# Reordering the vector work where the filter stage ends and the expert stage of batch 0 begins

### Which function is being tuned?

```python
    h = _layernorm(x, axis=-1) * (1 + ca) + sa
    x = x + ga * _L0_attn_ref(h, ...)
    h = _layernorm(x, axis=-1) * (1 + cb) + sb
    x = x + gb * _L0_ffn_ref(h, ...)

    # routing, inside _L0_ffn_ref
    scores = jax.nn.sigmoid(logits)
    sfc = scores + e_score_correction_bias[None, :]
    group_scores = sfc.reshape(T, N_GROUP, gs).max(axis=-1)
    _, gidx = jax.lax.top_k(group_scores, TOPK_GROUP)
...
    _, topk_idx = jax.lax.top_k(masked, TOP_K)
    tw = jnp.take_along_axis(scores, topk_idx, axis=1)
    tw = tw / (tw.sum(-1, keepdims=True) + 1e-20)
...
        o = jax.nn.silu(g) * u @ dn.T
```

### Which lines change?

VectorE does the acts of units 2 and 3 of batch 0 ahead of the residual and the tile statistics of batch 3 and the guess and first Newton step of the late norm; the other two Newton steps and `second_shift` stand behind the act of unit 4. The pieces of the late norm on ScalarE, its turns and the logits on TensorE, the low parts on GpSimd and the scores on ScalarE stand one unit later. Of the routing, the first two pieces stand together and the last is split in two (`route_chosen`, `route_weights`), so there are five steps as before; batch 1's start one unit later, those of batches 2 and 3 start where they did. For batch 0 the sum of the routing weights is written to and read from PSUM.

```diff
-NORMED_AT = ((0, 4), (0, 4), (0, 5), (0, 6), (0, 7), (0, 8))
-TURNED_AT = ((0, 5), (0, 8), (0, 10))
-SCALED_AT = ((0, 5), (0, 8), (0, 10))
-LOGITS_AT = ((0, 6), (0, 9), (0, 11))
-SCORES_AT = ((0, 6), (0, 9), (0, 11))
-ROUTE_AT = ((0, 7), (1, 1), (1, 8))
+NORMED_AT = ((0, 5), (0, 5), (0, 6), (0, 7), (0, 8), (0, 9))
+TURNED_AT = ((0, 6), (0, 9), (0, 11))
+SCALED_AT = ((0, 6), (0, 9), (0, 11))
+LOGITS_AT = ((0, 7), (0, 10), (0, 12))
+SCORES_AT = ((0, 7), (0, 10), (0, 12))
+ROUTE_AT = ((0, 8), (1, 1), (1, 8))
...
+        first_sum = bank[4][:, 3 * E * NJ + 64:3 * E * NJ + 64 + NJ]
...
-            def route_weights(b):
+            def route_chosen(b):
...
-                link(ve.tensor_reduce(weight_sum[:, at], score, AX_X, ALU.add))
-                link(ve.tensor_scalar(weight_sum[:, at], weight_sum[:, at], 1e-20, None, ALU.add))
+                link(ve.tensor_reduce(first_sum if b == 0 else weight_sum[:, at], score, AX_X, ALU.add))
+
+            def route_weights(b):
+
+                at = slice(b * NJ, (b + 1) * NJ)
+                score, _, _ = route_tables(b)
+                link(ve.tensor_scalar(weight_sum[:, at], first_sum if b == 0 else weight_sum[:, at], 1e-20, None, ALU.add))
                 link(ve.reciprocal(weight_sum[:, at], weight_sum[:, at]))
...
-            for b in range(HB, B):
-                residual(b)
-                tile_stats(b)
+            residual(HB)
+            tile_stats(HB)
             late, late_tables = slice(NJ, NT), norm_tables(7, NT - NJ)
-            norm_guess(late, late_tables)
-            newton_step(late, late_tables)
...
-                    if first and u in (RAW, RAW + 1):
+                    if first and u == RAW + 1:
+                        residual(HB + 1)
+                        tile_stats(HB + 1)
+                        norm_guess(late, late_tables)
                         newton_step(late, late_tables)
-                    if first and u == RAW + 1:
+                    if first and u == RAW + 2:
+                        newton_step(late, late_tables)
+                        newton_step(late, late_tables)
                         second_shift(late)
                     if isinstance(b, int):
                         for r, (rb, ru) in enumerate(ROUTE_AT):
-                            for step, route in enumerate((route_maxima, route_groups, route_masked, route_experts, route_weights)):
+                            for step, routes in enumerate(((route_maxima, route_groups), (route_masked,), (route_experts,), (route_chosen,),
+                                                           (route_weights,))):
                                 if (b, u) == (rb, ru + step):
-                                    route(1 + r)
+                                    for route in routes:
+                                        route(1 + r)
```

More of the change, by code:

```diff
@@ L972, in route_experts @@
                 link(last)
+            def route_chosen(b):
+                at = slice(b * NJ, (b + 1) * NJ)
+                score, _, _ = route_tables(b)
+                link(ve.scalar_tensor_tensor(score, left[:, at, 0:E], -BIG, score, ALU.is_equal, ALU.mult))
+                link(ve.tensor_reduce(first_sum if b == 0 else weight_sum[:, at], score, AX_X, ALU.add))
             def route_weights(b):
@@ L977, in route_weights @@
                 score, _, _ = route_tables(b)
-                link(ve.scalar_tensor_tensor(score, left[:, at, 0:E], -BIG, score, ALU.is_equal, ALU.mult))
-                link(ve.tensor_reduce(weight_sum[:, at], score, AX_X, ALU.add))
-                link(ve.tensor_scalar(weight_sum[:, at], weight_sum[:, at], 1e-20, None, ALU.add))
+                link(ve.tensor_scalar(weight_sum[:, at], first_sum if b == 0 else weight_sum[:, at], 1e-20, None, ALU.add))
                 link(ve.reciprocal(weight_sum[:, at], weight_sum[:, at]))
@@ L1043, in _ @@
             dve.wait_ge(tables_done, 1)
-            for route in (route_maxima, route_groups, route_masked, route_experts, route_weights):
+            for route in (route_maxima, route_groups, route_masked, route_experts, route_chosen, route_weights):
                 route(0)
```

### What does the profiler show before the change?

The page is one execution under the profiler, slowest core; times in us unless marked ns, Lnnn a source line. Parts: engine busy times, 40 slices in busy tenths (PEclk is TensorE's granted clock), DMA queues, the critical chain, the costliest instruction groups (busy, mean ns, idle before and its releaser), DMA issues.

```text
span 273.4 us, 4438 instructions
## 1 busy us (share of the span) xinstructions
PE 250.9 (92%) x1303; PEld 205.3 (75%) x1303; DVE 214.3 (78%) x496; ACT 151.2 (55%) x286; POOL 165.1 (60%) x144
## 2 busy tenths in 40 slices
PE   1899899989999979979999999999979999999993
PEld 0778776868979859957787888786758888888871
DVE  2999899999998899885899599998276765676651
ACT  2578876737273135169975563655455545654551
POOL 1425549895869845285597655556465566556661
PEclk9999999999999988999999999999999999999998
DMA  5895003012101000494330484640486533347301
GB/s 149 267 423 230 0 7 109 2 58 60 59 0 38 23 0 12 114 186 126 106 95 26 123 154 135 134 125 12 113 164 158 146 124 108 114 126 146 113 0 38
DMA packets 18066, 28.17 MB, mean 103 GB/s; under 512 B 3193, under 2 KB 7934, under 8 KB 17534
## 3 DMA queue, kind: packets, MB, share of 16 engines
q1 hardware_dynamic: 17470, 23.74, 33.0%
q0 software_dynamic: 576, 4.19, 4.0%
HBM read 26.62 MB, written 1.31 MB: 102 GB/s over the span
## 4 chain that ended last, share of the span: by engine, by line
DVE 27%; POOL 24%; issue 22%; PE 17%; ACT 5%; DMA 2%; POOLq 1%; SPq 1%; DVEq 0%; ACTq 0%
POOL act_lo L511 24%; PE bank L1114 4%; PE bank L1116 3%; PE bank L1115 3%; DVE y L895 3%; DVE bank L898 3%; DVE bank L865 2%; DMA wmod<-in_wmod 2%; ACT xhat L671 2%; DVE gates L854 1%; DVE bank L864 1%; DVE y L906 1%; DVE tok_lo L883 1%; PE bank L1138 1%; DVE act L1079 1%
## 5 line engine op out<-in xcount | busy, mean ns | idle before, releaser
L511 POOL TENSOR_TENSOR act_lo<-act,act_hi 128x512 fp32r<-128x512 f32 x68 | 87.9, 1295 | 56.1 <-ACT act_hi L713 55.7
L1079 DVE TENSOR_TENSOR act<-bank,pair_weights 128x512 f32<-128x512 f32 x62 | 42.7, 689 | 29.4 <-PE bank L1116 21.0
L1114 PE MATMUL bank<-tok_hi,w_lo 128*128 128x512 f32 (+1 forms) x136 | 56.0, 412 | 3.3 <-DVE y L906 1.7
L724 ACT ACTIVATE bank<-bank 128x512 f32<-128x512 f32 x62 | 36.0, 581 | 39.3 <-PE bank L1116 39.3
L713 ACT ACTIVATE act_hi<-act 128x512 fp32r<-128x512 f32 x68 | 42.5, 624 | 25.9 <-DVE act L1083 22.5
L1116 PE MATMUL bank<-tok_hi,w_hi 128*128 128x512 f32 (+1 forms) x136 | 54.1, 398 | 0.0
L1115 PE MATMUL bank<-tok_lo,w_hi 128*128 128x512 f32 (+1 forms) x136 | 54.0, 397 | 0.0
L1083 DVE TENSOR_TENSOR act<-bank,act 128x512 f32<-128x512 f32 x62 | 42.9, 691 | 5.9 <-ACT bank L724 1.9
L1114 PEld LDWEIGHTS bank<-tok_hi,w_lo 128*128 128x128 f32 x136 | 25.9, 191 | 10.2 <-DVE act L1083 2.8
L1114 PE MATMUL bank<-act_hi,w_lo 128*128 128x512 f32 x68 | 27.7, 407 | 3.5 <-ACT moe_t L718 1.9
L1116 PEld LDWEIGHTS bank<-tok_hi,w_hi 128*128 128x128 f32 x136 | 25.9, 190 | 6.2
(11 more groups left out here) (165 smaller groups left out, 510.3 us busy)
## 6 DMA issues: line engine op xcount, KB each, us to landing
pair_weights<-comb_rows SPq DMA_DIRECT2D x128, 128.0 KB, 3.1
w_stage<-in_w_experts SPq DMA_DIRECT2D x8, 384.0 KB, 3.3
x<-in_x SPq DMA_DIRECT2D x4, 256.0 KB, 4.0
fwd_hi<-in_fwd_hi POOLq DMA_DIRECT2D x1, 1024.0 KB, 5.2
fwd_lo<-in_fwd_lo POOLq DMA_DIRECT2D x1, 1024.0 KB, 7.8
inv_hi<-in_inv_hi POOLq DMA_DIRECT2D x1, 1024.0 KB, 9.8
inv_lo<-in_inv_lo POOLq DMA_DIRECT2D x1, 1024.0 KB, 12.2
out<-x SPq DMA_DIRECT2D x4, 256.0 KB, 2.4
```

The source lines that it names most:

```text
L511: gp.tensor_tensor(act_lo[:, half_slot(u)], act[:, u % USLOTS], act_hi[:, half_slot(u)].bitcast(F32), ALU.subtract).then_inc(act_lo_done, 1)
L724: sc.activation(gate[:] if u < PAIRS else silu_shared[:], gate[:], ACT.Silu).then_inc(silu_done, 1)
L1079: ve.tensor_tensor(act[:, u % USLOTS], bank[UP_BANKS[u % USLOTS]][:], pair_weights[:, u % WSLOTS], ALU.mult).then_inc(gated_done, 1)
L1114: te.matmul(dst, sl, mh, start=start, stop=False)
```

### How fast was the old version?

| what | value |
|---|---|
| time, median of 3 runs | 275.89 us (275.76 to 277.4) |
| the profiled execution's own time | 275.16 us |
| its span in the profile | 273.4 us |
| TensorE (PE) busy | 250.9 us, 92% |
| VectorE (DVE) busy | 214.3 us, 78% |
| GpSimd (POOL) busy | 165.1 us, 60% |
| ScalarE (ACT) busy | 151.2 us, 55% |

### Faster or slower?

New time over old: 1.0051, so slower.

| | before | after |
|---|---|---|
| median of 20 runs, us | 275.61 | 276.93 |
| lowest to highest, us | 273.63 to 278.41 | 275.8 to 279.97 |
| ratio to before, 95% interval | | 1.0051 (1.0031 to 1.007) |
| span of the profiled execution, us | 273.4 | 275.4 |

The kernel became 1.3 us slower, within 1% and clear of noise. The two profiled executions differ by 2.0 us.

What follows compares the result with a forecast made beforehand. TensorE, hardly waiting from 123.6 us on, was taken as the bound, by where its program stands at the late norm's first turn. 275.9 + 1.6 = 277.5 us (1.45 lost, perhaps 0.2 more); predicted 277.6, range 275.5 to 279.2.

Steps and rivals of the forecast that it cites:

- The mechanism: First turn of late norm: 3.09 us of work behind act 3 puts the shift near 125.6, the turn 3.6 us later.
- The removal of the other wait, before the products of unit 5: TensorE before the products of unit 5: its 1.46 us stall mostly goes, as act 2 starts up to 3.09 us earlier.
- the balance of TensorE's waits: TensorE at the late norm's first turn: 3.6 us later, one unit (2.17 us) more done, so 1.45 us lost.
- 0.2 more at the second turn: Late norm's second turn on TensorE: ScalarE, with later pieces behind it, may add 0.2 us.
- act 3 ended 0.1 us later than forecast: VectorE, unit 3: act 3 waits for unit 0's low part (near 118.2), ending near 119.65 instead of 121.1 us.
- Act 2 began only 1.03 us earlier: VectorE, unit 2: act 2 starts up to 3.09 us earlier, if its routing weights have landed.
- The clock, given one case in three: TensorE after the long stall: clock may fall, some 1.2 us more, near 278.7 us; about one case in three.
- the routing is the same work in other places, under TensorE's time: Moved and recut routing pieces: same work in other places, hidden under TensorE's time; no term in the sum.
- the shorter weight sum ends ahead of a wait of VectorE for TensorE and gives nothing: Batch 0's routing weight sum on VectorE: 0.90 us becomes some 0.2, ahead of a wait for TensorE; no gain.
- The strongest way to the other side: Late norm's chain is not what TensorE waits for; only the removed 1.46 us stall counts: 274.5 us. No separate chance given.

### Why was the prediction right in its total and wrong in some of its steps?

The forecast was 277.6 us, most likely within 1%; the time is 276.93 us, 1.3 us over before (ratio 1.0051, 1.0031 to 1.007). It is the sum of two effects: VectorE's new order costs 3.2 us, and cutting the last piece of the routing in two gives 2.1 back. The forecast had the first, too small, and not the second.

**Main cause: the new order on VectorE, +3.2 us.** With the old order put back into the changed kernel and nothing else, it took 273.69 us (0.9933 of before) instead of 276.93 (1.0051). The mechanism was forecast rightly: act 3 (VectorE's two products of unit 3) can't start before the low part of unit 0 is done (118.2 us), so the work moved behind it (3.09 us) makes the shift of the late norm (the second norm of batches 1 to 3) late, and TensorE, which runs in program order, meets the first turn with nothing else to do. The trace after the change has this as one idle time of 4.08 us before the turn at 128.07, where before it was 0.67 at 123.64. The removal of the other wait, before the products of unit 5, came true too: 1.46 us became 0.39.

**The step that was mis-sized: the balance of TensorE's waits.** The forecast put the loss at 1.45 us of waiting, and 0.2 more at the second turn, which in the trace has no wait. The waits measured are 0.39 + 4.08 after and 1.46 + 0.67 before, a loss of 2.34 us. Of the missing 0.9 us, 0.7 are the shift itself: it took 0.87 us instead of 0.17, because in its new place it fell on an operation of GpSimd, and it ended with it at 126.3 us. The Trainium skill's page "SBUF — State Buffer", section "Who interferes with whom", says that a VectorE instruction with two inputs in SBUF contends with a GpSimd instruction that reads SBUF; the shift reads two tiles from there, and these two lengths agree. The rest is small: act 3 ended 0.1 us later than forecast, and the turn began 1.73 us after the shift instead of 1.65. Act 2 began only 1.03 us earlier, since its routing weights landed at 116.65 (VectorE idle for 2.06 us), and so 0.39 us of the wait for unit 5 stayed; this made the turn no later, as act 3 waited until 118.34 for the low part of unit 0 in any case.

**The clock, given one case in three, came down.** After the 4.08 us idle the granted clock was 0.57 from 128 to 132 us, the lower level, 1.2 GHz, for part of that stretch; before, it was 1.00 there. From the turn to the next down product took 3.45 us, and 1.88 with the wait filled by matmuls of no use, which kept the clock at 1.00: 1.57 us lost on the spot, against 1.2 forecast. Waits and clock together, 2.34 + 1.57, are the 3.91 us by which the changed kernel is late at the down product of unit 5. For this case the forecast was 278.7 us, 1.8 over what was measured. How much reaches the end is open: the filled kernel took 276.21 us (1.0032, 1.0003 to 1.006), 0.5 us less by the ratios, with overlapping intervals. The Trainium skill's page "TensorE: Matmul & The Clock Gate", section "What's actually happening", gives 1.2 GHz for an idle array; the trace agrees after this wait.

**The step that failed: "the routing is the same work in other places, under TensorE's time".** The new pieces alone, in the kernel before, took 273.80 us (0.9923, 0.9887 to 0.9958): 2.1 us less. Only the split of the last piece counts: alone it gave 273.83 us (0.992), the first two put together alone 275.10 us (0.9989, 0.9952 to 1.0025). The forecast looked at TensorE to 180 us and found it nearly always busy, 19.62 of the 20 us from 160 on; it took this to hold to the end, and did not ask what the short waits were. There were two of 0.38 us for low parts, at 173.4 us and, beyond what it looked at, at 189.5 us. They had one cause: VectorE's long last piece (2.6 us with the output's addition, from 167.24 to 169.84 at the first of them) delayed the next act, its high part, its low part and the down product. Split around one act, it leaves 1.23 and 0.62 us, and neither wait is in the trace. By the starts of the down products the two places give back 0.59 and 0.94 us, and two units behind the routing of batch 1 another 0.4. In the changed kernel, where the routing of batch 1 starts a unit later, the old pieces cost more: with them put back it took 280.52 us (1.0187), 3.7 us over the changed one, and its trace shows the weights of batch 1 too late for TensorE's turn of them (0.46 us of waiting at 149.79) and for the first act of batch 1 (VectorE idle 3.10 us for the DMA, 1.72 in the changed kernel), behind which TensorE waits 1.08 us more. At the start of batch 2 its clock was 0.65 from 204 to 208 us, where the changed kernel's was 1.00, and it loses 1.40 us there. What each of these adds to the end was not measured by itself.

**A step that held only where the clock was low:** "the shorter weight sum ends ahead of a wait of VectorE for TensorE and gives nothing". In the changed kernel's trace it is so: the add fell from 0.90 to 0.16 us, and VectorE's next wait for TensorE grew from 0.31 to 1.12 us. But there TensorE had been slow from 100 to 104 us (granted 0.60). In the executions with 1.00 in that stretch TensorE waits 0.83 us for the routing weights of batch 0 in the two kernels with the old sum (the new pieces alone, the first two together), and not at all in the three with the sum in PSUM (old order put back, wait filled, old pieces put back). In the total this isn't seen: the later places of the turns, logits and scores, together with that sum, cost 0.3 us by the ratios (0.9933 with the old order against 0.9923 with the pieces alone), within their intervals. A gain and a loss may hide in this; neither was measured by itself.

The sum of the parts, by ratios: -2.1 (pieces), +0.3 (places and sum, not distinguished from 0), +3.2 (order), +1.4 us. It must come near the 1.3 measured, as each kernel adds one part to the one before it, and so it is no check of the parts. That the total was near is luck: a loss sized 1.6 instead of 3.2 us stood beside a gain of 2.1 that was not seen. The strongest way to the other side, that only the removed wait of 1.46 us counts, did not occur: the late norm's chain was what TensorE waited for.

### What carries over to other kernels?

An earlier input is worth nothing to an engine that runs in program order if another input, further on in its program, gets later by more (here 1.07 us of waiting saved, 3.41 added): follow each moved piece to the place in the bottleneck's program that reads it. Where the bottleneck is 98% busy, ask of each remaining wait what ended it; here a wait of 0.38 us, twice, pointed at one long piece of side work between two links of the chain, and cutting that piece in two was worth 2.1 us. A total near the measured one does not show that its terms are right: one run with each part undone does.

### What did the runs show of the hardware that was not expected?

Some small VectorE operations on SBUF last about as long as the GpSimd operation that they meet, and others do not. The same add of 128x4 numbers took 0.90 us at 105.12 before, ending as GpSimd's row did (103.44 + 2.54 = 105.98), and 0.16 us with its input in PSUM while GpSimd was at work in the same way (103.40 + 2.54). The reciprocal of the same numbers, from SBUF to SBUF, took 0.18 us beside the same GpSimd row. In the trace with the pieces put back, the test of the groups took 1.38 us and the masked copy 1.27 us; the shortest in the traces are 0.18 and 0.30 us, and lengths between, such as 0.5 us, are there too.

```profile
103.44 2.54 POOL L491 TENSOR_TENSOR y_lo<-even_odd,y_hi 128x512 fp32r<-128x512 f32 x2
...
103.40 2.54 POOL L492 TENSOR_TENSOR y_lo<-even_odd,y_hi 128x512 fp32r<-128x512 f32 x2
105.26 0.18 DVE L987 RECIPROCAL weight_sum<-weight_sum 128x4 f32<-128x4 f32 x1
```

(The first row is of the kernel before, the other two are of the changed one.)

The clock after one and the same wait differs from one execution to another. All traces have an idle time of about 1.66 us before the matmuls near 101 us; the granted clock from 100 to 104 us was 0.58 before, 0.60 after and 0.65 with the split alone, but 1.00 in the traces with the order put back, the wait filled, the pieces put back, the pieces alone and the first two together. The same holds for the wait at the start of batch 2: 1.92 us before and 2.05 with the split alone, with no fall, but 2.00 us with the old order put back, where it was 0.75 from 196 to 200 us, and 1.77 with the pieces put back, where it was 0.65 from 204 to 208. The length of the wait alone doesn't tell, then.

This is part of the spread of a kernel's runs, but not all of it. With the old order put back the two runs with a mean granted clock of 0.999 and 1.000 took 272.1 and 272.24 us, and the two at 0.984 took 275.62. Of the kernel before, timed beside it, one run at 0.989 took 273.84 us and one at 1.000 took 276.48.
